# One core, attention and a 64-expert layer: side work of VectorE and GpSimd re-ordered, the third partial sum loaded in four paced quarters, both closing pairs' products put ahead of the sums

## Chip, cores and metric

One core of a Trainium2 chip runs the whole program. The metric is device time in microseconds (us), median of the runs: 539.53 us before, from three runs between 539.12 and 539.80. In texts and rows PE is TensorE, DVE is VectorE, ACT is ScalarE, POOL is GpSimd and SP is SyncE, which here only issues DMAs; PEld is PE's weight load.

## What is computed

```
x = x + attn(layernorm(x))        # 2048 tokens of 256, 16 heads of 16, window 32, 16 global tokens
h = layernorm(x)
scores = softmax(h @ gate_w.T);  topk_w, topk_idx = top_k(scores, 6)     # 64 experts
buf[e, pos] = h[token]                                  # at most C = 384 places for each expert
eo = (silu(buf @ w_gate.T) * (buf @ w_up.T)) @ w_down.T
y[token] += eo[e, pos] * weight
x = x + y + (silu(h @ sh_gate.T) * (h @ sh_up.T)) @ sh_down.T            # shared part, width 352
```

attn adds a residual and a layer norm of its own. All data are float32.

## The kernel before, in words

The tokens are 16 tiles of 128. Each engine has its own instruction stream, written by hand in the functions of its block, and waits on semaphores; nothing re-orders a stream later.

**Attention** runs as a software pipeline, `steps(step)`: in step s tile a = s is projected, tile b1 = s - 1 scored (PE line 683), b2 = s - 2 multiplied with the values, c = s - 3 gets its residual (`residual(c)`), and d1 = s - 4 and d2 = s - 5 go through the router. `moments(q)` takes mean and variance of a piece of x on VectorE (1, 3, 4, 4 and 4 tiles, `PIECES`); `norms` and `residual_norms` make scales of them on GpSimd. `global_values()` copies the values of the 16 global tokens into the four `VW` buffers, eight copies on VectorE. For each tile c, VectorE writes `veps`, GpSimd raises it to the power -0.5 (`root(c)`, line 1917), and VectorE then writes the normalised rows `XR` (`rows(c)`, line 1511), which PE turns (line 696) in the step after.

**The store of expert rows.** GpSimd scatters each tile's rows, six indirect DMAs per tile (line 1952), into the DRAM tensor `expert_rows`, which must be zero first. The zeros are written by 24 DMAs of 1088 KB each (`zero_piece`, line 478), eight for each third t = 0, 1, 2 of the tensor, on the same GpSimd queue. Tile d2 = t may be scattered only when third t has landed:

```
if d2 < TPE:
    pool.wait_ge(tile_zeroed[d2], 16 * ZN)
```

In one step GpSimd does `root(c)`, then zero pieces, then a copy, a sum `Macc` and the six scatters of tile d2. `order_constants()` fills small constants for the later ranking of the experts.

**Experts.** PE works through the 64 experts in pairs of two; ScalarE writes the weighted results `YE` (line 1318), and GpSimd adds them to one of three DRAM sums with indirect DMAs (line 1967): `acc_b`, `out` and `acc_c`, in turn, up to expert 53 (`LAST_C`); after that `acc_b` for even and `out` for odd experts. A scatter waits until the one before it into the same sum has landed.

**Closing.** SP loads `acc_c` in one DMA of 2 MB into `XB` (line 611), then `acc_b` in quarters into `SMX` (line 614) when GpSimd signals `b_closed`, then `out` in quarters into `XB` (line 618), and stores the result in quarters (line 621). VectorE adds the quarters to `X1` (`add_quarter`, line 1797). The shared part of the last four tiles, two pairs NPAIR = 5 and 6, is computed by PE in the same stretch (lines 838, 849 and 863), with products on VectorE (`tail_product`, line 1790) and sums (`pair_add`, line 1605).

Of the kernel before, what the change touches and what calls it, by code (L numbers as in the profile page):

```python
# [33 lines left out]
NT = T // P  # L34
# [23 lines left out]
UN = 4  # L58
YS = 6
XS = 6  # L60
LAG = 4
LAST_C = 53
FC = 3
# [7 lines left out]
NORMED = (0, 1, NQ, 2 * NQ)  # L71
# [50 lines left out]
def build(nc, x, glob, ln_s, ln_b, wq, wk, wv, wo, gate, w1, w2, shg, shu, shd, out):  # L122
# [4 lines left out]
    with ExitStack() as ctx:  # L127
# [199 lines left out]
        b_closed, out_closed = sem("b_closed"), sem("out_closed")  # L327
        c_back, b_back, out_back = sem("c_back"), sem2("b_back", 4), sem2("out_back", 4)
# [152 lines left out]
        def _(sp):  # L481
# [88 lines left out]
            with sp.Else():  # L570
# [35 lines left out]
                sp.wait_ge(dn_done, 2 * EX)  # L606

            last = Step(LAST_C)
            sp.wait_ge(y_stored[y_home(last)], last.turn(32, 32, YS))
            sp.wait_ge(dn_done, LAST_C + 2)  # L610
            sp.dma_start(XB[:, :, :], tokens(acc_c, 0, NT)).then_inc(c_back, 16)
            sp.wait_ge(b_closed, 1)
# [13 lines left out]
        def _(pe):  # L626
# [40 lines left out]
            def step(s):  # L667
# [140 lines left out]
                if live(b2):  # L808
                    pe.wait_ge(xt_evac, min(a + 1, NT))
                    if live(c):  # L810
                        pe.wait_ge(aot_evac, c + 1)
                    pe.wait_ge(vw_loaded[b2 % UN], vw_all(b2))
                    if b2 == 0:
                        pe.wait_ge(glob_values, 1)
                    for n in range(RG):
                        pe.wait_ge(pt_evac, RG * b2 + n + 1)
                        for k in range(DC):
                            for e in range(2):
                                h = 8 * k + 2 * n + e
                                for q in range(NB):  # L820
                                    mm = pe.matmul(O_ps[q * BLK:(q + 1) * BLK, h, :],  # L821
                                                   PT[0:NK, n, NB * k + q, e * BLK:(e + 1) * BLK],
                                                   VW[0:NK, b2 % UN, q, h, :], start=True, stop=True)
                        mm.then_inc(pv_done, 1)
# [28 lines left out]
            def pair_down(p):  # L853
# [4 lines left out]
                else:  # L858
                    pe.wait_ge(sh_add, NL + 2 * min(p, NPAIR))
# [228 lines left out]
            def closing():  # L1088
# [3 lines left out]
                pair_gate(NPAIR + 1)  # L1092
                pair_down(NPAIR)
                pair_up(NPAIR + 1, pair_halves())
                pair_down(NPAIR + 1)
# [276 lines left out]
        def _(dve):  # L1372
# [40 lines left out]
            def global_values():  # L1413

                dve.wait_ge(glob_done, 2)
                for t in range(UN):
# [107 lines left out]
            def step(s):  # L1524
# [38 lines left out]
                if b1 == 0:  # L1563
                    global_values()
                    moments(2)
                if b1 == 1:
                    moments(3)
                    moments(4)
                if b1 == 2:
# [222 lines left out]
            def closing():  # L1792
# [7 lines left out]
                dve.wait_ge(c_back, 16)  # L1800
                for k in range(4):
                    add_quarter(k, XB, 1 + k)
                tail_product(NPAIR)
                for k in range(4):
                    dve.wait_ge(b_back[k], 16)
                    add_quarter(k, XA, 5 + k)
                tail_product(NPAIR + 1)
# [3 lines left out]
                pair_add(NPAIR)  # L1811
                pair_add(NPAIR + 1)
# [15 lines left out]
        def _(pool):  # L1828
# [55 lines left out]
            norms(2 * NQ, 2 * NQ)  # L1884
            residual_norms(0, NQ)
            residual_norms(NQ, NT - NQ)
            for k in range(ZN):
                zero_piece(pool, 1, k).then_inc(tile_zeroed[1], 16)
# [22 lines left out]
            def step(s):  # L1911
# [9 lines left out]
                if s == LF + 3:  # L1921
                    order_constants()
                if c * 2 in range(ZN):
                    for k in (2 * c, 2 * c + 1):
# [6 lines left out]
                if live(d2):  # L1931
# [17 lines left out]
                    for k in range(TOPK):  # L1949
                        if c == NT - 1 and k == TOPK // 2:  # L1950
# [3 lines left out]
                                                oob_is_err=False).then_inc(slot_stored[d2 % UN], 16)  # L1954

# [50 lines left out]
            last_b = Step(EX - 2)  # L2006
            pool.wait_ge(y_stored[y_home(last_b)], last_b.turn(32, 32, YS))
            pool.sem_inc(b_closed, 1)
# [38 lines left out]
```

## Time and profile before

| | |
|---|---|
| median of three runs | 539.53 us |
| the profiled execution | 542.53 us, of which the span of the trace is 540.7 us |
| PE busy | 504.5 us, 93% of the span |
| DVE, ACT, POOL busy | 363.2, 295.3 and 334.2 us |
| DMA share, first nine fortieths of the span | 0.8 to 0.9 and over |
| PE's share of the chain that ended last | 52% |

Busy time is a union over instructions; the span is the profiled execution from its first to its last instruction. The median of the runs is 3.00 us below the profiled execution. Times in the rows are counted from the start of the span.

### The profile page before, as it was taken

What the parts mean: (1) busy time and instruction counts of PE and PEld (TensorE: products, weight loads), DVE (VectorE), ACT (ScalarE), POOL (GpSimd) and SP (SyncE); (2) the same over time, 40 slices, a digit from 0 to 9 for tenths busy, and PEclk for the clock granted to TensorE, in tenths of its full rate; (3) what the DMA queues carried; (4) which work ended last, traced back from release to release, by engine and by line L of the source; (5) the groups of instructions that cost most, each with busy time, mean ns of one, the idle gap of its engine ahead of it and who ended that gap; (6) DMA issues with size and microseconds to landing.
All of it is one profiled execution on the core that took longest, in us unless ns stands there. A gap on an engine that the chain in (4) does not pass through costs nothing.

```text
span 540.7 us, 13610 instructions
## 1 busy us (share of the span) xinstructions
PE 504.5 (93%) x4267; PEld 436.6 (81%) x4267; DVE 363.2 (67%) x1118; ACT 295.3 (55%) x899; POOL 334.2 (62%) x362
## 2 busy tenths in 40 slices
PE   7799999989999979899999999999999999999833
PEld 6698999878889969678888988888888888888722
DVE  3885788998998997675746556555565665556336
ACT  3697878997999973112243544554454454444300
POOL 4554246675666567870067768778888777776820
PEclk8997999997998988999999999999999999999976
DMA  8999999993222322227879999999999999987488
GB/s 284 386 357 364 404 403 381 351 375 119 89 96 103 97 84 96 94 107 239 246 173 234 251 254 247 257 252 275 247 261 285 265 270 242 257 190 164 51 234 263
DMA packets 72754, 126.35 MB, mean 234 GB/s; under 512 B 11329, under 2 KB 50049, under 8 KB 69601
## 3 DMA queue, kind: packets, MB, share of 16 engines
q1 hardware_dynamic: 46384, 65.57, 39.0%
q0 software_dynamic: 23616, 52.72, 36.2%
q10 hardware_dynamic: 2672, 7.09, 3.6%
q8 instruction: 37, 0.61, 0.4%
q14 instruction: 45, 0.36, 0.2%
HBM read 60.95 MB, written 62.32 MB: 228 GB/s over the span
## 4 chain that ended last, share of the span: by engine, by line
PE 52%; DMA 3%; issue 1%; DVE 1%; POOL 0%; SPq 0%; ACT 0%; POOLq 0%; DVEq 0%; ACTq 0%
PE PS L1012 17%; PE PS L1025 10%; PE PS L1016 8%; PE PS L1034 6%; PE PS L999 4%; PE PS L863 3%; PE PS L849 2%; DMA SMX<-acc_b 1%; DMA out<-YE,dest 1%; PE PS L838 1%; DMA acc_b<-YE,dest 1%; DVE X L1797 0%; POOL out L1967 0%; SPq L614 0%; ACT YE L1318 0%
## 5 line engine op out<-in xcount | busy, mean ns | idle before, releaser
L1952 POOL DMA_INDIRECT expert_rows<-XR,slot x96 | 95.4, 993 | 59.0 <-PE PS L683 33.1
L1967 POOL DMA_INDIRECT acc_b<-YE,dest x46 | 67.5, 1468 | 50.2 <-ACT YE L1318 39.2
L1318 ACT ACTIVATE YE<-PS,wsel 104x256 f32<-104x256 f32 (+14 forms) x128 | 49.9, 470 | 76.2 <-PE PS L1034 76.2
L1967 POOL DMA_INDIRECT out<-YE,dest x46 | 68.6, 1492 | 21.6 <-issue 10.1
L1742 DVE TENSOR_TENSOR PT<-SL,PS 128x216 f32<-128x216 f32 (+12 forms) x64 | 23.2, 362 | 80.9 <-ACT SL L1305 79.9
L1144 ACT ACTIVATE SMX<-SMX,smax 128x112 f32<-128x112 f32 x256 | 75.0, 387 | 2.5 <-DVE smax L1555 2.5
L1967 POOL DMA_INDIRECT acc_c<-YE,dest x36 | 53.0, 1472 | 14.3 <-issue 8.2
L1733 DVE COPY XET<-PS 128x432 f32<-128x432 f32 (+12 forms) x64 | 36.5, 572 | 12.9 <-PE PS L999 11.9
L1305 ACT ACTIVATE SL<-PS 128x216 f32<-128x216 f32 (+12 forms) x64 | 21.6, 337 | 41.4 <-PE PS L1012 40.8
L1541 DVE SCALAR_TENSOR_TENSOR SMX<-PS,mask 128x448 f32<-128x448 f32 x64 | 35.3, 613 | 6.3 <-PE PS L683 6.3
L750 PE MATMUL PS<-ident,SMX 128*112 128x128 f32 x240 | 35.7, 295 | 2.7 <-ACT SMX L1144 2.6
L1012 PE MATMUL PS<-XET,W 128*128 128x256 f32 (+9 forms) x192 | 37.4, 338 | 0.0
L1153 ACT COPY PT<-PS 112x512 f32<-112x512 f32 x64 | 34.7, 591 | 2.0 <-PE PS L750 1.7
L1750 DVE TENSOR_TENSOR PT<-SL,PS 48x104 f32<-48x104 f32 (+14 forms) x128 | 33.4, 261 | 3.2 <-ACT SL L1307 0.3
L1012 PEld LDWEIGHTS PS<-XET,W 128*128 128x128 f32 x192 | 30.8, 190 | 4.2 <-issue 3.6
L750 PEld LDWEIGHTS PS<-ident,SMX 128*112 128x112 f32 x240 | 28.9, 145 | 5.2 <-issue 3.2
L1555 DVE TENSOR_REDUCE smax<-SMX 128x8 f32<-128x896 f32 x32 | 33.1, 1073 | 0.0
L1307 ACT ACTIVATE SL<-PS 48x216 f32<-48x216 f32 (+12 forms) x64 | 21.1, 330 | 20.7 <-PE PS L1016 20.1
L821 PE MATMUL PS<-VW,PT 112*64 112x17 f32 x960 | 30.9, 211 | 1.0 <-ACT PT L1153 1.0
L821 PEld LDWEIGHTS PS<-VW,PT 112*64 112x64 f32 x960 | 29.3, 138 | 2.9 <-ACT PT L1153 1.1
L683 PE MATMUL PS<-KW,QT 32*128 32x112 f32 x512 | 27.5, 281 | 0.2
L683 PEld LDWEIGHTS PS<-KW,QT 32*128 32x128 f32 x512 | 24.4, 186 | 1.1 <-ACT KW L1170 0.4
(242 smaller groups left out, 1165.0 us busy)
## 6 DMA issues: line engine op xcount, KB each, us to landing
expert_rows<-zero POOLq DMA_DIRECT2D x24, 1088.0 KB, 15.9
W<-in_w SPq DMA_DIRECT2D x24, 368.0 KB
XB<-in_w SPq DMA_DIRECT2D x15, 368.0 KB, 3.9
SMX<-in_w SPq DMA_DIRECT2D x15, 368.0 KB
XG<-expert_rows SPq DMA_DIRECT2D x18, 204.0 KB, 4.0
XG<-expert_rows SPq DMA_DIRECT2D x14, 238.0 KB, 4.5
W<-in_w SPq DMA_DIRECT2D x24, 128.0 KB
VS<-expert_rows SPq DMA_DIRECT2D x10, 238.0 KB, 4.7
```

The source lines that it names most:

```text
L683: mm = pe.matmul(S_ps[:, g, NB * k + w, :], QT[r, b1 % 2, k, w].rearrange("p e q -> p (e q)"), KW[r, b1 % 2, k, w, :], start=True, stop=True)
L750: mm = pe.transpose(PT_ps[:, n, k, :], SM[:, b2 % 2, NJ * n + k, :], ident[:, :])
L821: mm = pe.matmul(O_ps[q * BLK:(q + 1) * BLK, h, :], PT[0:NK, n, NB * k + q, e * BLK:(e + 1) * BLK], VW[0:NK, b2 % UN, q, h, :], start=True ...
L1012: mm = pe.matmul(PS[:, 2 + q, u * MAIN:u * MAIN + n], W1S[j][:, d, u * P:(u + 1) * P], XET[:, q, d, 0:n], start=(d == 0), stop=(d == DC - 1))
L1016: mm = pe.matmul(PS[0:W1C - 2 * P, TAIL[q], 0:n], W1S[j][:, d, 2 * P:W1C], XET[:, q, d, 0:n], start=(d == 0), stop=(d == DC - 1))
L1025: pe.matmul(PS[0:h, 5 + t, c], HE[:, e.slot, 0, t * h:(t + 1) * h], W2S[j][:, 0, :], start=opens, stop=False)
L1144: i = act.activation(SM[:, b % 2, h], SM[:, b % 2, h], ACT.Exp, bias=smax[:, b % 2, h:h + 1])
L1318: act.mul(YE[0:h, y_home(e), t, :], PS[0:h, 5 + t, e.odd * D:(e.odd + 1) * D], wsel[0:h, home(e), t:t + 1]).then_inc(y_ready, 1)
L1541: dve.scalar_tensor_tensor(out=sm, in0=sp_, scalar=SM_SCALE, in1=mk, op0=ALU.mult, op1=ALU.add).then_inc(s_read, 1)
L1733: dve.tensor_copy(XET[:, e.odd, :, 0:n], PS[:, e.odd, :].rearrange("p (c n) -> p c n", c=DC)[:, :, 0:n]).then_inc(et_evac, 1)
L1952: pool.indirect_dma_start(rows, bass.IndirectOffsetOnAxis(ap=slot[:, d2 % UN, k:k + 1], axis=0), XR[:, d2 % UN, :], None, bounds_check=EX ...
L1967: pool.indirect_dma_start(target, bass.IndirectOffsetOnAxis(ap=dest[0:h, home(e), t:t + 1], axis=0), YE[0:h, y_home(e), t, :], None, bound ...
```

## The change

Four edits, and what goes with them:

1. VectorE. `global_values()` is cut in two calls, one `VW` buffer in step 1 and three in step 2. `moments(2)` and `moments(3)` both stand in step 2, `moments(4)` in step 3 ahead of `clear()`.
2. GpSimd. `norms` goes in groups of four tiles; `residual_norms(0, NQ)` stands between them. The eight pieces of third 1 are issued in step 3 behind `root(0)` and no longer before the steps. The pieces of third 2 come in steps 4 to 7, two in each, before in steps 3 to 6. `order_constants()` moves from step 9 to step 4, behind the rest of that step.
3. `acc_c` is loaded in four quarters, each behind a count of finished experts (55, 57, 59, 59), each with a semaphore of its own; SP waits itself for the last scatter into `acc_b`.
4. The closing on VectorE: both pairs' products and the first pair's sum stand ahead of the `acc_b` sums. PE's closing order stays.

```diff
+C_BACK = (LAST_C + 2, LAST_C + 4, LAST_C + 6, LAST_C + 6)
-NORMED = (0, 1, NQ, 2 * NQ)
+NORMED = (0, 1, NQ, 2 * NQ, 3 * NQ)
...
-            sp.wait_ge(dn_done, LAST_C + 2)
-            sp.dma_start(XB[:, :, :], tokens(acc_c, 0, NT)).then_inc(c_back, 16)
-            sp.wait_ge(b_closed, 1)
+            for k, n in enumerate(C_BACK):
+                sp.wait_ge(dn_done, n)
+                sp.dma_start(XB[:, k * NQ:(k + 1) * NQ, :], tokens(acc_c, k * NQ, NQ)).then_inc(c_back[k], 16)
+            last_b = Step(EX - 2)
+            sp.wait_ge(y_stored[y_home(last_b)], last_b.turn(32, 32, YS))
...
-                    if b2 == 0:
-                        pe.wait_ge(glob_values, 1)
+                    if b2 < 2:
+                        pe.wait_ge(glob_values, b2 + 1)
...
                 if b1 == 0:
-                    global_values()
+                    global_values(0, 1)
+                if b1 == 1:
+                    global_values(1, UN)
                     moments(2)
-                if b1 == 1:
                     moments(3)
+                if b1 == 2:
                     moments(4)
-                if b1 == 2:
                     clear()
...
                 dve.wait_ge(d2_done, NPAIR)
-                dve.wait_ge(c_back, 16)
                 for k in range(4):
+                    dve.wait_ge(c_back[k], 16)
                     add_quarter(k, XB, 1 + k)
                 tail_product(NPAIR)
+                for p in range(NPAIR + 1, NPAIR + NTP):
+                    if p > NPAIR + 1:
+                        dve.wait_ge(d2_done, p - 1)
+                    tail_product(p)
+                    pair_add(p - 1)
                 for k in range(4):
                     dve.wait_ge(b_back[k], 16)
                     add_quarter(k, XA, 5 + k)
-                tail_product(NPAIR + 1)
                 for k in range(3):
                     dve.wait_ge(out_back[k], 16)
                     add_quarter(k, XB, 9 + k)
-                pair_add(NPAIR)
-                pair_add(NPAIR + 1)
+                pair_add(NPAIR + NTP - 1)
...
             norms(NQ, NQ)
-            norms(2 * NQ, 2 * NQ)
             residual_norms(0, NQ)
+            norms(2 * NQ, NQ)
+            norms(3 * NQ, NQ)
             residual_norms(NQ, NT - NQ)
-            for k in range(ZN):
-                zero_piece(pool, 1, k).then_inc(tile_zeroed[1], 16)
...
-                if s == LF + 3:
-                    order_constants()
-                if c * 2 in range(ZN):
-                    for k in (2 * c, 2 * c + 1):
+                if c == 0:
+                    for k in range(ZN):
+                        zero_piece(pool, 1, k).then_inc(tile_zeroed[1], 16)
+                if (c - 1) * 2 in range(ZN):
+                    for k in (2 * c - 2, 2 * c - 1):
                         zero_piece(pool, 2, k).then_inc(tile_zeroed[2], 16)
...
+                if c == 1:
+                    order_constants()
...
-            last_b = Step(EX - 2)
-            pool.wait_ge(y_stored[y_home(last_b)], last_b.turn(32, 32, YS))
-            pool.sem_inc(b_closed, 1)
             landed(2)
             pool.sem_inc(out_closed, 1)
```

GpSimd's stream at the end of the set-up and in steps 3 and 4, before (`rt` and `res_scale` belong to `residual_norms` of 12 tiles, `rstd` is `root(c)`):

```order
L1859 TENSOR_SCALAR rt<-mv 128x12
L1860 TENSOR_TENSOR rt<-rt,power 128x12 [waits cst]
L1861 TENSOR_TENSOR res_shift<-neg,rt 128x12 [waits cst]
L1862 TENSOR_SCALAR res_scale<-rt 128x12
L478 DMA expert_rows<-zero 64x2x2176 x8
L1917 TENSOR_TENSOR rstd<-veps,power 128x1 [waits var_ready]
L478 DMA expert_rows<-zero 64x2x2176 x2
```

and with the change, from the norms of the last four tiles on:

```order
L1859 TENSOR_SCALAR vt<-mv 128x4 [waits var1_ready]
L1860 TENSOR_SCALAR neg<-mv 128x4 [waits cst]
L1861 TENSOR_TENSOR scale<-vt,power 128x4
L1862 TENSOR_TENSOR shift<-neg,scale 128x4 [waits cst]
L1868 TENSOR_SCALAR rt<-mv 128x12
L1869 TENSOR_TENSOR rt<-rt,power 128x12 [waits cst]
L1870 TENSOR_TENSOR res_shift<-neg,rt 128x12 [waits cst]
L1871 TENSOR_SCALAR res_scale<-rt 128x12
L1925 TENSOR_TENSOR rstd<-veps,power 128x1 [waits var_ready]
L479 DMA expert_rows<-zero 64x2x2176 x8
L1925 TENSOR_TENSOR rstd<-veps,power 128x1 [waits x2_ready,var_ready]
```

`root(0)` now stands ahead of the eight DMAs of third 1, and still behind the norms of the last four tiles and the 12-tile residual norms.

GpSimd in step 7, from `root(4)` to `root(5)`, before:

```order
L1917 TENSOR_TENSOR rstd<-veps,power 128x1 [waits x2_ready,var_ready]
L1929 COPY XR<-token 128x1
L1936 TENSOR_TENSOR Macc<-Macc,M 128x64 [waits macc_ready,m_ready,pos_done]
L1952 DMA expert_rows<-XR,slot 24576x272 [waits token_ready,wts_ready,s_done,slot_ready,tile_zeroed2]
L1952 DMA expert_rows<-XR,slot 24576x272 x5
```

and with the change:

```order
L1925 TENSOR_TENSOR rstd<-veps,power 128x1 [waits x2_ready,var_ready]
L479 DMA expert_rows<-zero 64x2x2176 x2
L1938 COPY XR<-token 128x1
L1945 TENSOR_TENSOR Macc<-Macc,M 128x64 [waits macc_ready,m_ready,pos_done]
L1961 DMA expert_rows<-XR,slot 24576x272 [waits token_ready,wts_ready,s_done,slot_ready,tile_zeroed2]
L1961 DMA expert_rows<-XR,slot 24576x272 x5
```

The last two pieces of third 2 are now issued in the step whose scatters wait for third 2.

VectorE in the closing, from the third `acc_b` quarter to the end, before (`SG<-TH,PS` is the second pair's product, `X<-PS,res_shift,X` the sum of a pair's tile):

```order
L1797 TENSOR_TENSOR X<-X,SMX 128x1024 [waits b_back2,summed]
L1797 TENSOR_TENSOR X<-X,SMX 128x1024 [waits b_back3,summed]
L1790 TENSOR_TENSOR SG<-TH,PS 128x512 [waits u2_done,th2_ready,summed]
L1790 TENSOR_TENSOR SG<-TH,PS 128x256 [waits u2_done,th2_ready]
L1797 TENSOR_TENSOR X<-X,XB 128x1024 [waits out_back0]
L1797 TENSOR_TENSOR X<-X,XB 128x1024 [waits out_back1,summed]
L1797 TENSOR_TENSOR X<-X,XB 128x1024 [waits out_back2,summed]
L1605 SCALAR_TENSOR_TENSOR X<-PS,res_shift,X 128x256 [waits d2_done,summed]
L1605 SCALAR_TENSOR_TENSOR X<-PS,res_shift,X 128x256
L1605 SCALAR_TENSOR_TENSOR X<-PS,res_shift,X 128x256 [waits d2_done]
L1605 SCALAR_TENSOR_TENSOR X<-PS,res_shift,X 128x256
L1797 TENSOR_TENSOR X<-X,XB 128x1024 [waits out_back3,sh_add]
```

and with the change, from the first pair's sum on, right behind the second pair's product:

```order
L1611 SCALAR_TENSOR_TENSOR X<-PS,res_shift,X 128x256 [waits d2_done]
L1611 SCALAR_TENSOR_TENSOR X<-PS,res_shift,X 128x256
L1803 TENSOR_TENSOR X<-X,SMX 128x1024 [waits b_back0]
L1803 TENSOR_TENSOR X<-X,SMX 128x1024 [waits b_back1,summed]
L1803 TENSOR_TENSOR X<-X,SMX 128x1024 [waits b_back2,summed]
L1803 TENSOR_TENSOR X<-X,SMX 128x1024 [waits b_back3,summed]
L1803 TENSOR_TENSOR X<-X,XB 128x1024 [waits out_back0,summed]
L1803 TENSOR_TENSOR X<-X,XB 128x1024 [waits out_back1,summed]
L1803 TENSOR_TENSOR X<-X,XB 128x1024 [waits out_back2,summed]
L1611 SCALAR_TENSOR_TENSOR X<-PS,res_shift,X 128x256 [waits d2_done,summed]
L1611 SCALAR_TENSOR_TENSOR X<-PS,res_shift,X 128x256
L1803 TENSOR_TENSOR X<-X,XB 128x1024 [waits out_back3,sh_add]
```

The second product and the first pair's sum moved ahead of the four `acc_b` sums; one pair sum instead of two stands between the third and the last `out` sum.

## Rows read from the trace of the kernel before

**Rows 1.** The page's head:

```profile
span 540.7 us, 13610 instructions
```

**Rows 2.** Timeline, steps 3 and 4: start us, us, engine line op, [idle before <-releaser]:

```profile
38.96 0.40 DVE L1561 TENSOR_SCALAR XN<-X,scale,shift 128x256 f32<-128x256 f32 x1
...
40.30 4.98 POOL L478 DMA_DIRECT2D expert_rows<-zero  x8
...
46.00 0.41 DVE L1511 TENSOR_SCALAR XR<-X,mv,rstd 128x256 f32<-128x256 f32 x1 [4.51 <-POOL rstd L1917]
...
58.18 0.26 DVE L1520 RECIPROCAL rden<-PS 128x16 f32<-128x16 f32 x1 [1.12 <-PE PS L821]
```

**Rows 3.** Table of stretches: length, busy us of each engine, granted clock, DMA share, GB/s:

```profile
24.86:26.68 1.82, 1.11 (x6) 1.15 (x7) 1.82 (x4) 1.41 (x6) 1.64 (x4) 0.66 1.02 421
29.23:30.93 1.70, 1.70 (x18) 1.70 (x17) 1.70 (x10) 1.70 (x7) 0.00 (x0) 1.00 0.98 383
37.11:40.37 3.26, 3.26 (x23) 3.00 (x24) 3.16 (x10) 3.23 (x10) 3.02 (x5) 1.00 0.65 251
95.00:107.00 12.00, 11.95 (x198) 10.84 (x194) 11.29 (x33) 11.42 (x41) 7.40 (x11) 1.00 0.99 360
122.11:128.30 6.19, 6.19 (x22) 5.30 (x23) 4.64 (x8) 4.62 (x14) 4.67 (x6) 0.54 0.45 151
```

**Rows 4.** Timeline of PE, the scores of three tiles in steps 9 to 11:

```profile
107.37 2.11 PE L683 MATMUL PS<-KW,QT 32*128 32x112 f32 x32
118.64 1.69 PE L683 MATMUL PS<-KW,QT 32*128 32x112 f32 x32
133.52 1.69 PE L683 MATMUL PS<-KW,QT 32*128 32x112 f32 x32
```

**Rows 5.** Timeline of POOL, steps 6 to 8:

```profile
81.67 1.34 POOL L478 DMA_DIRECT2D expert_rows<-zero  x2
...
95.17 0.59 POOL L1917 TENSOR_TENSOR rstd<-veps,power 128x1 f32<-128x1 f32 x1
...
99.19 1.05 POOL L1952 DMA_INDIRECT expert_rows<-XR,slot  x1 [3.04 <-PE PS L683]
...
106.65 0.59 POOL L1917 TENSOR_TENSOR rstd<-veps,power 128x1 f32<-128x1 f32 x1
```

**Rows 6.** Line 478 in 81.0:83.2 us, issue to landing of those two zero pieces:

```profile
DMA to landing us min/median/max: 9.1/10.9/12.7
```

**Rows 7.** Timeline of DVE, POOL and PE, steps 8 to 10:

```profile
108.83 0.41 DVE L1511 TENSOR_SCALAR XR<-X,mv,rstd 128x256 f32<-128x256 f32 x1
...
117.54 1.84 DVE L1484 TENSOR_SCALAR over<-place 128x6 f32<-128x6 f32 x1
...
118.39 0.95 POOL L1892 MEMSET YE<- 128x1024 f32 x1
...
122.11 0.69 PE L696 MATMUL PS<-ident,XR 128*128 128x128 f32 x2 [1.77 <-DVE XR L1511]
```

**Rows 8.** Line 1967 in 484.6:484.7 us, issue to landing of expert 55's second scatter:

```profile
DMA to landing us min/median/max: 7.2/7.2/7.2
```

**Rows 9.** Timeline of POOL, ACT and SP, experts 57 to 63:

```profile
492.71 1.43 POOL L1967 DMA_INDIRECT out<-YE,dest  x1 [2.52 <-DVE dest L1723]
493.23 1.55 ACT L1318 ACTIVATE YE<-PS,wsel 96x256 f32<-96x256 f32 x4 [2.35 <-PE PS L1034]
...
516.51 1.44 POOL L1967 DMA_INDIRECT out<-YE,dest  x1 [0.30 <-issue]
516.93 2.42 SPq L614 DMA_DIRECT2D SMX<-acc_b  x4
```

**Rows 10.** Timeline of DVE and PE, the end:

```profile
528.82 3.73 DVE L1797 TENSOR_TENSOR X<-X,XB 128x1024 f32<-128x1024 f32 x3
528.96 5.34 PE L863 MATMUL PS<-shd_s,SG 128*128 128x256 f32 x12 [11.21 <-DVE SG L1790]
...
535.24 1.22 DVE L1797 TENSOR_TENSOR X<-X,XB 128x1024 f32<-128x1024 f32 x1
```

More of the change, by code:

```diff
@@ L326, in build @@
         y_stored = sem2("y_stored", YS)
-        b_closed, out_closed = sem("b_closed"), sem("out_closed")
-        c_back, b_back, out_back = sem("c_back"), sem2("b_back", 4), sem2("out_back", 4)
+        out_closed = sem("out_closed")
+        c_back, b_back, out_back = sem2("c_back", 4), sem2("b_back", 4), sem2("out_back", 4)
         summed, out_stored = sem("summed"), sem("out_stored")
@@ L606, in _ @@
                 sp.wait_ge(dn_done, 2 * EX)
+                sp.wait_ge(out_closed, 1)
             last = Step(LAST_C)
             sp.wait_ge(y_stored[y_home(last)], last.turn(32, 32, YS))
-            sp.wait_ge(dn_done, LAST_C + 2)
-            sp.dma_start(XB[:, :, :], tokens(acc_c, 0, NT)).then_inc(c_back, 16)
-            sp.wait_ge(b_closed, 1)
+            for k, n in enumerate(C_BACK):
[3 more added lines that the diff above has]
+            sp.wait_ge(y_stored[y_home(last_b)], last_b.turn(32, 32, YS))
             for k in range(4):
@@ L858, in pair_down @@
                 else:
-                    pe.wait_ge(sh_add, NL + 2 * min(p, NPAIR))
+                    pe.wait_ge(sh_add, NL + 2 * max(min(p, NPAIR), p - 1))
                 hid, ps = pair_home(p)
@@ L1091, in closing @@
                 pair_up(NPAIR, pair_halves())
[L1092 to L1095, printed above, removed]
+                for p in range(NPAIR + 1, NPAIR + NTP):
+                    pair_gate(p)
+                    pair_down(p - 1)
+                    pair_up(p, pair_halves())
+                pair_down(NPAIR + NTP - 1)
             with pe.If(full < 1):
@@ L1411, in _, with global_values @@
             dve.memset(zero[:, :], 0.0).then_inc(zero_ready, 1)
-            def global_values():
+            def global_values(first, end):
                 dve.wait_ge(glob_done, 2)
-                for t in range(UN):
+                for t in range(first, end):
                     for k in range(NB):
@@ L1799, in closing @@
                 dve.wait_ge(d2_done, NPAIR)
-                dve.wait_ge(c_back, 16)
                 for k in range(4):
+                    dve.wait_ge(c_back[k], 16)
                     add_quarter(k, XB, 1 + k)
                 tail_product(NPAIR)
+                for p in range(NPAIR + 1, NPAIR + NTP):
+                    if p > NPAIR + 1:
+                        dve.wait_ge(d2_done, p - 1)
+                    tail_product(p)
+                    pair_add(p - 1)
                 for k in range(4):
```

## Prediction

> **What bounds the kernel now.** I read the page first: of a span of 540.7 us [rows 1] PE is busy for most, and the chain that ended last runs through PE to the end of the experts and through DMA and VectorE behind them. So a delay that reaches PE in the attention steps, or VectorE in the closing, is paid in full, and nothing in between gives it back: no later wait is for a fixed time. The table of stretches and the timeline then show three places where PE is made to wait, and these are what the change touches.
>
> In step 3 VectorE stands still for 4.51 us in front of `rows(0)`, because GpSimd is busy issuing eight zero DMAs (40.30, 4.98 us) before it can do `root(0)` [rows 2]. In step 9 VectorE's small `over`, 6 elements wide, takes 1.84 us, ending when GpSimd's memset of `order_constants` ends (118.39 + 0.95); PE then waits 1.77 us for the rows [rows 7], and its granted clock is 0.54, near the lower of its two levels (1.2 of 2.4 GHz), for the next 6 us [rows 3]. From 118.64 the next scores come 14.88 us later, against 11.27 us for the step before [rows 4]. In the closing PE idles 11.21 us until the second pair's product, which stands behind the `acc_b` sums on VectorE; VectorE in turn waits for PE's last products before its last sum at 535.24 [rows 10].
>
> Between 95 and 107 us the DMA engines are full (share 0.99, 360 GB/s) [rows 3]. That decides the largest term below.
>
> **The change part by part.** All sums are against the profiled execution; its 542.53 us are 3.00 above the median, and I carry differences over to the median. About 0.2%, 1.1 us, is what a measurement here can tell from no change.
>
> *Step 2 and 3, VectorE and GpSimd: +0.6.* The six copies and `moments(2)` no longer stand ahead of the scores' evacuation in step 2. ScalarE is busy nearly throughout there and takes up most of that; I count -0.3. In step 3 `moments(4)`, as long as a `moments` call before (1.70 [rows 3]), now follows the normalisation that ends at 39.36 [rows 2]: 41.06. Behind it, on GpSimd, come the norms of four tiles, 1.82, and the 12-tile residual norms, 3.26 [rows 3], and only then `root(0)`: 41.06 + 1.82 + 3.26 = 46.14, against 45.28 before, when the zero issues ended [rows 2]. The stall in front of `rows(0)` keeps its size: what is late next is the norms instead of the issues. That is +0.9, less 0.3. Bounds: -1.0, if PE's shorter single wait leaves its clock high for a step; +1.5, if the residual, 1.7 us later behind `moments(4)`, holds ScalarE's copy and the next scores by as much.
>
> *Third 1 of the zeros* is issued some 6 us later. Its scatters come in step 6, three steps on, behind third 0's: nothing waits for it. But the DMA engines lose those 6 us, so the queue will be no shorter later.
>
> *Step 7, the last two pieces of third 2: +10.5.* Before, they were issued at 81.67, a step ahead of their scatters; the second, issued some 0.67 later, landed 12.7 us after that [rows 5, 6], 13.4 us behind the pair's start. Now the pair follows `root(4)`, at 95.17 + 0.59 = 95.76, and the very next scatters need all of third 2. In the same place of the step, behind six scatters on the same queue and beside ScalarE's fill of another sum, I take the same 13.4 us: 109.2. Before, those scatters started at 99.19, waiting for PE's scores only [rows 5]: +10.0. GpSimd's queue is in order, and `root(5)` stands behind the six scatters: 106.65 [rows 5] becomes 116.65, its end 117.24, and `rows(5)` moves from 108.83 [rows 7] to 117.3, +8.5. VectorE has everything else of that step done; PE waits for the rows. Then comes what step 10 showed: after the wait, from the rows' turn at 122.11 [rows 7] to the next scores at 133.52 [rows 4], 11.4 us, against 9.4 from the end of `rows(5)` (109.24) to 118.64 without a wait. Another +2.0. The low bound is a pair that has the engines to itself: two pieces of 1088 KB, 2.23 MB at 360 GB/s [rows 3], are 6.2 us behind the issue's end at 97.1, so 103.3; then `root(5)` is at 110.8, `rows(5)` at 111.4, and the term is 2.6 + 2.0 = +4.6. Nothing at all would need a landing by 99.19, 3.4 us behind the pair's start, which the same bandwidth excludes. The high bound is +13, if the fills beside it take a further fifth of 13.4 us. I take 10.5, since the pair at 81.67 is the nearest row in place, queue and company.
>
> The Trainium skill (DMA: Bandwidth & Descriptors, Queues, rings and completion order) says that a ring's descriptors are taken in order and that each engine goes round the queues that have work. By that rule the pair waits behind the scatters and shares with the fill; this trace agrees, with 9.1 and 12.7 us for two pieces.
>
> *`order_constants` from step 9 to step 4: -3.6.* The step at 118.64 falls from 14.88 to 11.27 [rows 4]. In step 4 the same memset stands beside `rows(1)`, behind which VectorE has 1.12 us of idle time until PE's products end [rows 2]; a delay of even 1.84 would pass it by 0.7, on rows that PE turns only when its scores are done. I count nothing; bounds 0 and +3.6, the price in step 9.
>
> The Trainium skill (SBUF — State Buffer, SBUF: two separate sides) says that VectorE and GpSimd share a port pair, held for a whole instruction, the loser blocked. By that rule the memset costs in any step where a VectorE instruction of the kind meets it, and the move into step 4 would bring back up to 1.84 us there. The 1.84 us of `over` agree with it.
>
> *`acc_c` in quarters: -1.6.* Expert 57's scatter was issued 2.52 us behind the end of the one before, where 0.30 is the usual gap [rows 9]. The profile names a `dest` of VectorE, but that one belongs to a later expert; expert 55's scatter into the same sum was issued near 484.7 and landed 7.2 us later, 491.9 [rows 8], while the 2 MB load ran. With a quarter or two in flight instead, 2.2 us can go. From there GpSimd issues without a break up to 516.51 [rows 9]. But ScalarE has the next pair's `YE` only from 493.23 [rows 9], so I count 1.6; bounds 0 and -2.2. The later quarters are hidden by the experts that are left.
>
> *SP's own wait: -0.3.* Its first load followed GpSimd's last issue (516.51) by 0.42 [rows 9], and the hop through GpSimd goes. Bounds 0 and -0.4.
>
> *Closing order: -1.8.* PE's last products (528.96, 5.34 us [rows 10]) now run right after its earlier ones, since their input is ready before the `acc_b` quarters land. On VectorE the three `out` sums end at 528.82 + 3.73 = 532.55; one pair sum of two instructions, 0.9, follows, then the last sum at 533.45 against 535.24 [rows 10]. The sums cannot start much earlier than 528.8, because their loads have only just landed.
>
> Sum: 0.6 + 10.5 - 3.6 - 1.6 - 0.3 - 1.8 = +3.8, so 546.3 for the profiled execution and **543.3** for the median. The bounds of the terms that stay within this case give 540.6 to 546.
>
> **Rivals.**
>
> A. *The pair lands quickly.* For it: 13.4 us is from another step, and the last scatters before it are nearly drained. Against it: the share of 0.99. With +4.6 in place of +10.5 the sum is -2.1: 537.4. It decides from a landing before about 105.4 us, 3.8 ahead of 109.2, where the sum crosses zero.
>
> B. *No stall at all in step 7* (PE's scores still end last), or step 3 gains as well: without the term -6.7, with step 3 at its low bound -8.3: 532.8 to 531.2. The bandwidth speaks against it.
>
> C. *The closing gives only its order.* GpSimd's wait at expert 57 stays or returns at a later scatter, as the quarters sent last meet the scatters there. For it: the last two quarters together are half the old load. Then +5.4: 544.9.
>
> D. *`order_constants` does not do what its move says*: its stall only changes place, to step 4. +7.4: 546.9. Against it: the 1.12 us of idle time in that step. The rule of the Trainium skill (SBUF — State Buffer, SBUF: two separate sides) on the port pair, named above, speaks for it.
>
> **How the numbers follow.** Forecast 0.52, A 0.20, B 0.11, C 0.12, D 0.05. The range takes in the forecast's bounds, C and A whole and a part of B: 534 to 546.5. Faster by over 0.2%: B, nearly all of A, 0.30. Within: the rest of A and the lowest end of the forecast, 0.12. Slower: 0.58. As cases of both signs matter, the forecast's own range is 540.6 to 546.
>
> **What would show it.** In the profile of the changed kernel: GpSimd's first scatter of tile 2 waits some 10 us behind the two zero issues in step 7, with a DMA as releaser, and VectorE's `rows(5)` shows an idle time of about 8 us with `rstd` as releaser; after it PE's granted clock is at its lower level for some 6 us. `rows(0)` still waits 3 to 5 us for `rstd`. The step after 118 us (shifted) is near 11 us, with no 1.8 us `over`. The scatter of expert 57 follows with a gap near 0.3, and PE's last products show no idle time of 11 us before them. The forecast is wrong if the first scatter of tile 2 starts within 4 us of its old place, or if the closing shortens by more than 6 us.

## The result, and the profile after

| | before | changed |
|---|---|---|
| median, same chip, four runs each | 539.66 us (539.12 to 539.85) | 547.82 us (545.60 to 548.81) |
| ratio of the changed kernel to before | | 1.0147, 95% interval 1.0115 to 1.0179 |
| the profiled execution's span | 540.7 us [rows 1] | 547.1 us |

The changed kernel is slower by 8.2 us. The forecast was slower by 3.8, and 547.8 lies above the range.

The page's head of the changed kernel:

```profile
span 547.1 us, 13621 instructions
```

Where the time went is read first from PE's scores, one instruction group per tile. Timeline of PE, changed kernel, tiles 7 to 10 (start us, us, engine line op):

```profile
97.08 1.69 PE L687 MATMUL PS<-KW,QT 32*128 32x112 f32 x32
107.89 2.42 PE L687 MATMUL PS<-KW,QT 32*128 32x112 f32 x32
129.49 1.69 PE L687 MATMUL PS<-KW,QT 32*128 32x112 f32 x32
140.07 1.69 PE L687 MATMUL PS<-KW,QT 32*128 32x112 f32 x32
```

From 107.89 the next scores come 21.60 us later, where before it was 11.27; the step behind it takes 10.58, where before it was 14.88 [rows 4]. The first is the stall of step 7, the second the step that `order_constants` has left. GpSimd's timeline of the changed kernel shows the first:

```profile
82.19 1.32 POOL L479 DMA_DIRECT2D expert_rows<-zero  x2
...
96.19 1.33 POOL L479 DMA_DIRECT2D expert_rows<-zero  x2
109.87 1.09 POOL L1961 DMA_INDIRECT expert_rows<-XR,slot  x1 [11.89 <-PE PS L687]
...
117.42 0.59 POOL L1925 TENSOR_TENSOR rstd<-veps,power 128x1 f32<-128x1 f32 x1
```

The pair that stood at 81.67 is now at 96.19, and tile 2's first scatter, 3.04 us behind its predecessor before [rows 5], has 11.89 us of idle time. The name of the releaser misleads: the scores it names began at 107.89, and a profile puts a wait for several semaphores down to one. The landing of line 479 in 86 to 100 us, and who waited in 95 to 130 us (us in total, times, longest), of the changed kernel:

```profile
DMA to landing us min/median/max: 7.4/9.8/12.2
```

```profile
DVE XR L1516 <- POOL rstd L1925: 9.4, 1, 9.4
...
PEld PS L700 <- DVE XR L1516: 8.6, 1, 8.6
```

The second piece, sent some 0.67 us behind 96.19, landed at 109.1, and the scatter follows at 109.87. From there the chain is GpSimd's queue, `rstd`, VectorE's rows, PE.

The table of stretches of the changed kernel (length, busy us of each engine, granted clock, DMA share, GB/s):

```profile
40.00:45.00 5.00, 3.71 (x94) 3.29 (x90) 1.18 (x4) 4.50 (x16) 4.61 (x8) 0.97 0.15 42
...
110.00:119.00 9.00, 0.63 (x6) 0.33 (x4) 0.75 (x3) 0.37 (x2) 7.28 (x10) 0.50 1.02 374
119.00:129.00 10.00, 10.00 (x103) 9.17 (x102) 8.42 (x25) 8.03 (x24) 6.49 (x9) 0.79 0.81 278
```

Two things stand there. PE idles through 110 to 119 and its granted clock is 0.50, the lower of its two levels, and 0.79 in the ten us behind. And the DMA engines, whose share was 0.73 in 40 to 45 us before, now nearly stand still there, 0.15, until third 1's pieces are issued from 44.86.

The last `YE` and the scatters of experts 58 and 59 before, POOL and ACT, which [rows 9] does not show:

```profile
496.19 1.43 POOL L1967 DMA_INDIRECT acc_b<-YE,dest  x1 [0.30 <-DMA out<-YE,dest]
...
499.66 1.87 POOL L1967 DMA_INDIRECT out<-YE,dest  x1 [0.30 <-issue]
...
504.64 1.55 ACT L1318 ACTIVATE YE<-PS,wsel 92x256 f32<-92x256 f32 x4 [3.16 <-PE PS L1034]
```

The closing of the changed kernel, POOL, ACT, SP, DVE and PE, answering to these and to [rows 9, 10]:

```profile
496.89 1.43 POOL L1978 DMA_INDIRECT out<-YE,dest  x1 [0.76 <-issue]
...
500.93 1.43 POOL L1978 DMA_INDIRECT acc_b<-YE,dest  x1 [0.88 <-ACT YE L1323]
...
506.43 2.09 POOL L1978 DMA_INDIRECT out<-YE,dest  x1 [2.33 <-ACT YE L1323]
508.82 2.22 POOL L1978 DMA_INDIRECT out<-YE,dest  x1 [0.30 <-issue]
510.59 1.55 ACT L1323 ACTIVATE YE<-PS,wsel 92x256 f32<-92x256 f32 x4 [3.16 <-PE PS L1038]
...
523.49 1.43 POOL L1978 DMA_INDIRECT out<-YE,dest  x1 [0.30 <-issue]
...
524.17 2.64 SPq L618 DMA_DIRECT2D SMX<-acc_b  x4
...
524.27 2.86 PE L867 MATMUL PS<-shd_s,SG 128*128 128x256 f32 x12 [0.58 <-DVE SG L1796]
530.19 1.23 DVE L1803 TENSOR_TENSOR X<-X,SMX 128x1024 f32<-128x1024 f32 x1 [5.19 <-DMA SMX<-acc_b]
...
541.69 1.22 DVE L1803 TENSOR_TENSOR X<-X,XB 128x1024 f32<-128x1024 f32 x1
```

The wait at expert 57 (2.52 us before) is down to 0.76, and 2.33 us stand at expert 59 instead. Counted back from the last `YE`, expert 58's first scatter comes at 9.66 us, before at 8.45, and expert 59's at 4.16, before at 4.98: the gain of 1.21 us at 57 is there at 58, where the scatter waits for its `YE`, and is gone at 59. PE's last products lost their 11.21 us of idle time. From the last `YE` (it starts at 510.59; before at 504.64) the end is 36.5 us away, before it was 36.1: the closing gained nothing.

The spans differ by 6.4 us, and they divide like this: to the first scores -1.6 (they start anywhere between 12.3 and 14.6 us in the executions of this study, so nothing is read from it); tile 0's scores to tile 10's +8.17; to the last `YE` -0.60; from there to the last scatter's issue +1.03; to the end -0.58.

### The profile page after: what moved, and what is told of

The parts are those of the page before. It is cut to its first block and busy times, and to the rows that moved or that the text cites. A ratio compares the mean times of both kernels' runs of the same rounds, so it can differ in the third digit from the quotient of the medians.

```text
span 547.1 us, 13621 instructions
## 1 busy us (share of the span) xinstructions
PE 503.2 (92%) x4267; PEld 435.8 (80%) x4267; DVE 361.6 (66%) x1118; ACT 295.3 (54%) x899; POOL 334.6 (61%) x366
## 5 line engine op out<-in xcount | busy, mean ns | idle before, releaser
L1739 DVE COPY XET<-PS 128x432 f32<-128x432 f32 (+12 forms) x64 | 36.6, 572 | 12.7 <-PE PS L1003 11.9
```

Of the source, the lines that this page charges most:

```text
L1739: dve.tensor_copy(XET[:, e.odd, :, 0:n], PS[:, e.odd, :].rearrange("p (c n) -> p c n", c=DC)[:, :, 0:n]).then_inc(et_evac, 1)
```

## The experiments

In these runs single executions of one kernel lie up to 5.4 us from their median (the kernel before: 534.9 to 541.9). So the medians stand here against before on the same chip, each with its ratio and the 95% interval of the ratio, and the traces' distances beside them; every trace is one execution. The prediction's 0.2% for what can be told from no change was too fine: the intervals here reach 0.25% to 0.6% to either side.

**1. Third 2's pairs back in steps 3 to 6 (against the changed kernel), and late alone (against before).**

```
-                if (c - 1) * 2 in range(ZN):
-                    for k in (2 * c - 2, 2 * c - 1):
+                if c * 2 in range(ZN):
+                    for k in (2 * c, 2 * c + 1):
```

> The changed kernel with the four pairs of third 2's zero pieces one step earlier again (steps 3 to 6). My theory, that the last pair's landing in step 7 is what costs: GpSimd's first scatter of tile 2 waits for PE's scores and no longer for a DMA, rows(5) waits under 1 us for rstd, scores 8 to 9 are 11 to 11.5 us apart instead of 21.6, and the time falls by 10 us to about 537.5. Rival, that the queue is too full in any step once third 1 is issued 6 us later: a stall of some 5 us or more stays and the time is 541 or higher.

Measured: 545.36 against 537.90 (ratio 1.0105, 1.0044 to 1.0167). My theory fell. Timeline of POOL, and the landing of the pair (line 479 in 82 to 84 us):

```profile
47.80 6.19 POOL L479 DMA_DIRECT2D expert_rows<-zero  x10
...
82.89 1.33 POOL L479 DMA_DIRECT2D expert_rows<-zero  x2
...
108.14 1.06 POOL L1961 DMA_INDIRECT expert_rows<-XR,slot  x1 [10.79 <-DMA expert_rows<-zero]
```

```profile
DMA to landing us min/median/max: 20.2/22.0/23.8
```

The pair was sent a whole step earlier and landed at about the same time: it takes 23.8 us where 12.7 was the figure before [rows 6]. The same stretches of this kernel say why:

```profile
40.00:45.00 5.00, 4.41 (x79) 4.19 (x77) 4.02 (x20) 3.11 (x10) 2.49 (x6) 1.00 0.03 10
45.00:50.00 5.00, 4.38 (x54) 4.09 (x52) 2.01 (x6) 3.45 (x14) 4.85 (x8) 0.58 0.35 125
```

In 35 to 50 us the engines moved 2.4 MB here (346, 10 and 125 GB/s in 5 us each) and 4.8 MB before (320, 272, 376). Third 1 is late by that, and third 2 stands behind it in the queue: the pair of 67.71 took 21.1 and 24.1 us to land as well. In the changed kernel, with 3.3 MB in the same 15 us and each pair a step later, the pair of 82.19 landed in 8.0 and 11.2 us; there the queue had caught up before the last pair was sent.

The same edit the other way round, on the kernel before:

> The kernel before with nothing changed but third 2's pairs, each one step later. My theory: the same stall of 9 to 10.5 us in step 7, so about 549 to 550. The rival, that the stall also needs the later issue of third 1: a shorter stall or none, 540 to 545.

Measured: 544.06 against 537.90 (1.0108, 1.0058 to 1.0157), some 6 us and not the 9 to 10.5 that I expected. Third 1 was early here (39.02), the engines' share was 0.85 to 1.02 from 35 to 50 us, and yet:

```profile
92.94 1.31 POOL L478 DMA_DIRECT2D expert_rows<-zero  x2
104.64 1.19 POOL L1952 DMA_INDIRECT expert_rows<-XR,slot  x1 [9.91 <-DVE slot L1490]
```

So the late pair is enough by itself, and so is the late third 1.

**2. Third 1 early, with the pairs late and early.** Its eight pieces go ahead of the last four tiles' norms, where GpSimd waits for VectorE's moments.

```
             norms(2 * NQ, NQ)
+            for k in range(ZN):
+                zero_piece(pool, 1, k).then_inc(tile_zeroed[1], 16)
             norms(3 * NQ, NQ)
...
-                if c == 0:
-                    for k in range(ZN):
-                        zero_piece(pool, 1, k).then_inc(tile_zeroed[1], 16)
```

> The changed kernel with third 1's eight zero pieces issued ahead of the last four tiles' norms, where GpSimd has nothing to do, some 8 us earlier; third 2's pairs stay in steps 4 to 7. My new theory, that the zeros' landing is set by the time for which the DMA engines stood still at 37 to 47 us and not by the step of the last pair: the engines stay at a share near 1 there, the last pair (issued near 94) lands some 8 us behind its issue, at 102 to 103, the wait in front of tile 2's scatters falls from 11.9 to 4 to 6 us, and the time by 4 to 6 us against the changed kernel. The rival, the prediction's own reason (the last pair's step alone): the wait stays above 9 us and the time within 2 us of the changed kernel.

Measured: 545.28 against 538.29 (1.0145, 1.0092 to 1.0197). The theory of the idle engines alone fell as well. Stretches of this kernel, POOL's rows, and the landing (line 479 in 94 to 96 us):

```profile
40.00:45.00 5.00, 3.56 (x90) 3.19 (x86) 1.08 (x4) 4.59 (x16) 4.61 (x7) 0.98 1.01 402
...
75.00:85.00 10.00, 10.00 (x145) 9.64 (x145) 8.37 (x28) 9.60 (x32) 6.63 (x10) 1.00 0.59 213
85.00:95.00 10.00, 10.00 (x122) 9.23 (x118) 8.63 (x24) 7.80 (x24) 6.79 (x8) 1.00 1.00 379
```

```profile
107.86 1.09 POOL L1960 DMA_INDIRECT expert_rows<-XR,slot  x1 [11.31 <-PE PS L687]
```

```profile
DMA to landing us min/median/max: 6.7/9.2/11.6
```

The queue had run so empty that the share was 0.59 at 75 to 85 us, and the pair of 94.76 still took 11.6 us. The share is back at 1.00 before it is sent, and the pair before it, of 80.76, had landed in 8.6 us: what it competes with is the traffic of that step and not zeros left over, above all ScalarE's fill of `out`, 2 MB, issued at 95.18 and landed 14.3 us later.

> The same with third 2's pairs a step earlier as well (steps 3 to 6). New theory: third 1 and third 2 are then both through before tile 2's scatters (last landing near 93), no wait for a DMA there, and the time is 8 to 11 us below the changed kernel, 1 to 3 below before. The rival, that the pairs alone decide: as e1_zeros_back.

Measured: 536.88 against 538.29 (0.9967, 0.9942 to 0.9993), as expected. The scatter waits 3.03 us for PE's scores, as before. The six cases side by side (the wait is the idle time of tile 2's first scatter; landing that of the last zero piece from its own issue; scores from tile 7's to tile 9's):

| | third 1 issued | last pair | landing | wait | scores 7 to 9 |
|---|---|---|---|---|---|
| before | 40.3 | 81.7 | 12.7 | 3.04 | 22.06 |
| e7 | 36.1 | 81.9 | 10.0 | 3.03 | 23.33 |
| e2 | 39.0 | 92.9 | 10.2 | 9.91 | 29.88 |
| e6 | 34.4 | 94.8 | 11.6 | 11.31 | 31.19 |
| e1 | 47.8 | 82.9 | 23.8 | 10.79 | 29.70 |
| changed | 44.9 | 96.2 | 12.2 | 11.89 | 32.41 |

Measured from e7's 23.33, either lateness costs 6 to 8 us by itself and both together 9, since the scatter waits for the last piece whatever made it late. By time, the changed kernel with its third 1 early (e6, 1.0145) cannot be told from the changed kernel (1.0147).

**3. root(0) ahead of the residual norms** (on top of e7):

```
-            residual_norms(NQ, NT - NQ)
...
+                if c == 0:
+                    residual_norms(NQ, NT - NQ)
```

> The same with the residual norms of tiles 4 to 15 issued behind root(0) instead of ahead of it. If rows(0)'s wait for rstd is on the path, it goes from some 3.5 us to under 1 us and the time falls by another 1 to 3 us. The rival, that PE's scores in step 4 wait for VectorE's own work by then: within 0.7 us of the kernel without it.

Measured: 534.10 against 538.29 (0.9928, 0.9901 to 0.9955), 2.8 us below e7. `rows(0)` still waits 2.21 us, not under 1, but tile 3's scores are followed by tile 4's after 10.46 us, against 15.07 in e7 and 13.79 in the changed kernel. PE has 2.5 us of idle time between the two in e7 and 0.2 in e8: the norms in front of `root(0)` were on the path. The other three kernels with `root(0)` ahead show no idle time of PE there and 11.69 (e10), 11.68 (e11) and 13.15 us (e9), at a granted clock of 0.85, 0.85 and 0.75 against e8's 1.00; what differs between the four is the clock. With those steps shorter, tile 2's first scatter waits 4.59 us for the zeros again: the DMA engines are what a further gain would meet there.

**4. order_constants alone, twice, and put back.**

```
-                if s == LF + 3:
-                    order_constants()
...
+                if c == 1:
+                    order_constants()
```

> The kernel before with order_constants moved alone, from step 9 to step 4. The prediction's term: the step that begins at about 118.6 falls from 14.9 to 11.3 us and nothing is paid in step 4, so 3.6 us faster than before. The rival, that rows(1) in step 4 pays beside the memset and that the two runs of before in this study differ in that step by more than it costs: 0 to 1.5 us faster.

> The kernel of e3_constants_alone once more, since its time (no difference) and its trace (steps 8 and 9 together 22.9 us against 25.5 in the two closing experiments) do not agree. If the trace of the step tells the time: 2 us faster than before, some 536 to 537. If the first time stands: within 0.7 us of before.

Measured: 538.07 against 538.29 (1.0009, 0.9978 to 1.0039) and 537.44 against 537.81 (0.9987, 0.9958 to 1.0016): no difference that can be told, and 3.6 us is excluded both times (at most 1.2 and 2.3 by the intervals). Steps 8 and 9 together are 22.9 and 22.7 us in the two traces, so the stall is gone from there (26.2 before, 25.5 in e4 and in e5, which leave `order_constants` in step 9). Part of it comes back in step 4; of the first of the two, POOL and DVE:

```profile
53.26 0.96 POOL L1892 MEMSET YE<- 128x1024 f32 x1
53.41 0.95 DVE L1511 TENSOR_SCALAR XR<-X,mv,rstd 128x256 f32<-128x256 f32 x1
```

The rows take 0.95 us there instead of 0.41, inside VectorE's slack: 0.57 us of idle time still follow. In the second run, as in the changed kernel, the step from tile 4's to tile 5's scores is 14.42 us instead of 12.82, but that is PE's clock and no wait. The first stretch of this step, of the changed kernel and of the first run:

```profile
56.96:62.23 5.27, 5.27 (x54) 5.07 (x51) 4.76 (x8) 3.73 (x13) 1.20 (x22) 0.68 1.01 392
```

```profile
54.83:58.50 3.67, 3.67 (x53) 3.56 (x51) 3.16 (x7) 3.61 (x13) 1.21 (x22) 1.00 1.01 391
```

PE is busy throughout both; the granted clock is 0.68 in one and 1.00 in the other, and that makes the 1.60 us. Why it fell there, with PE busy, in two of the nine executions that have `order_constants` in step 4, is not shown. And the price in step 9 was not the same in every execution. `over` took 1.84 us before [rows 7]; of e4 and of e2, where it began later against the memset:

```profile
116.27 1.39 DVE L1484 TENSOR_SCALAR over<-place 128x6 f32<-128x6 f32 x1
```

```profile
122.33 0.30 DVE L1484 TENSOR_SCALAR over<-place 128x6 f32<-128x6 f32 x1
```

Put back into step 9, on top of e8:

> The kernel of e8_root_ahead with order_constants put back from step 4 into step 9. The prediction's term says 3.6 us slower than e8; its trace of one execution against those of two others with order_constants in step 9 (26.2 and 25.5 us for steps 8 and 9 together, 22.9 without it) says 2 to 3 us. The rival, that the stall is hidden in most executions, as e3_constants_alone gave no difference: within 0.7 us of e8.

Measured: 537.73 against 539.04 (0.9969, 0.9936 to 1.0002); in the same batch the two kernels below, with `order_constants` in step 4, had 535.05 and 534.15. There it is worth 2 to 3.6 us by ratios and medians, though both differ from e9 in the load of `acc_c` too. Its trace does not show these in step 9 (11.36 us for that step; e8, without `order_constants` there, has 11.81). It shows 118.1 us from tile 0's to tile 10's scores against 112.8 to 114.4 in e8, e10 and e11, and most of that lies in steps ahead of step 9, at a granted clock of 0.75 and 0.76. Why the edit pays there and not on the kernel before stays open.

**5. The closing's order alone, and acc_c's quarters alone** (both on the kernel before):

```
                 tail_product(NPAIR)
+                tail_product(NPAIR + 1)
+                pair_add(NPAIR)
                 for k in range(4):
                     dve.wait_ge(b_back[k], 16)
                     add_quarter(k, XA, 5 + k)
-                tail_product(NPAIR + 1)
...
-                pair_add(NPAIR)
                 pair_add(NPAIR + 1)
```

> The kernel before with the closing's new order alone (both pairs' products and the first pair's sum ahead of the acc_b sums). The prediction's term: PE's 11.2 us of idle time before its last products goes, the last sum starts 1.8 us earlier, 537.8. The rival from the profile after, that the landing of the out loads sets the end whatever PE does: within 0.7 us of 539.6.

Measured: 537.83 against 537.90 (0.9988, 0.9958 to 1.0018); the time can't tell 1.8 us from nothing. From the last scatter's issue to the end it is 23.07 us, before 24.19: 1.1 us, not 1.8. The end of DVE's timeline of e4:

```profile
512.93 1.43 POOL L1967 DMA_INDIRECT out<-YE,dest  x1 [0.30 <-issue]
...
525.34 1.23 DVE L1797 TENSOR_TENSOR X<-X,XB 128x1024 f32<-128x1024 f32 x1 [0.28 <-DMA XB<-out]
...
526.79 1.22 DVE L1797 TENSOR_TENSOR X<-X,XB 128x1024 f32<-128x1024 f32 x1 [0.23 <-DMA XB<-out]
528.29 1.23 DVE L1797 TENSOR_TENSOR X<-X,XB 128x1024 f32<-128x1024 f32 x1 [0.27 <-DMA XB<-out]
...
530.46 1.23 DVE L1797 TENSOR_TENSOR X<-X,XB 128x1024 f32<-128x1024 f32 x1
```

The three `out` sums, back to back before [rows 10], now each wait a quarter of a us for their load: they run at the pace at which the quarters land.

The quarters alone:

```
-            sp.wait_ge(dn_done, LAST_C + 2)
-            sp.dma_start(XB[:, :, :], tokens(acc_c, 0, NT)).then_inc(c_back, 16)
+            for k, n in enumerate(C_BACK):
+                sp.wait_ge(dn_done, n)
+                sp.dma_start(XB[:, k * NQ:(k + 1) * NQ, :], tokens(acc_c, k * NQ, NQ)).then_inc(c_back[k], 16)
```

> The kernel before with acc_c in paced quarters alone (one after expert 55, one after 57, two after 59). The prediction's term: the 2.5 us wait at expert 57's scatter goes and the time falls by 1.6 to about 538. The rival (C): the wait only moves on to expert 59's scatter, which now shares the queues with the last two quarters, 2.3 us there, and the time stays within 0.7 us of 539.6.

Measured: 540.64 against 537.90 (1.0021, 0.9988 to 1.0055): no gain, as rival C had it. POOL's rows of e5, expert 57's second scatter and expert 59's first, and the landing of the former (line 1969 in 490.0 to 490.2 us):

```profile
490.11 1.43 POOL L1969 DMA_INDIRECT out<-YE,dest  x1 [0.30 <-issue]
...
497.88 1.95 POOL L1969 DMA_INDIRECT out<-YE,dest  x1 [2.77 <-ACT YE L1320]
```

```profile
DMA to landing us min/median/max: 6.6/6.6/6.6
```

It landed at 496.71, and the scatter into the same sum follows 1.17 us behind; before, at expert 57, the distance is 0.84 (491.87 to 492.71). In e8 the landing takes 6.1 us, to 491.24, and expert 59's scatter stands at 492.12. The last two quarters were sent at 490.0 and 490.4 in e5 and landed by 496.2, right beside that scatter; one sent behind the whole load, which landed at 494.0, took 3.3 us (before, 494.45). So in e5 and e8 the wait at 59 is the wait of 57 again, for a scatter that the last two quarters slowed; of the changed kernel the trace does not have that landing. The `YE` and the `dest` that the profile names there belong to a later pair.

> The kernel of e8_root_ahead with acc_c loaded whole again behind expert 55, as in the kernel before; the rest of the closing stays. The prediction's term says 1.6 us slower. My theory now: the wait only changes place, to expert 57's scatter and back to some 2.4 us in one piece, and the distance from the last YE to the last scatter's issue falls from 13.0 to 13.4 us in the quartered closings to 11.8: 0 to 1.5 us faster, or no change that can be measured against e8, where that distance is already 11.6.

> The kernel of e8_root_ahead with the last quarter of acc_c one pair of experts later (one quarter each behind experts 55, 57, 59 and 61). If two quarters in one go are what makes a scatter wait for the one before it, the wait of 1.2 to 2.8 us at expert 59's scatter into out falls below 1 us and the distance from the last YE to the end shortens by 0.5 to 1.5 us. The rival, that any quarter in flight beside a scatter holds up the next: the wait moves to expert 61's scatter and nothing is gained.

```
-C_BACK = (LAST_C + 2, LAST_C + 4, LAST_C + 6, LAST_C + 6)
+C_BACK = (LAST_C + 2, LAST_C + 4, LAST_C + 6, LAST_C + 8)
```

Measured: whole 535.05 (0.9927, 0.9899 to 0.9955), spread 534.15 (0.9924, 0.9890 to 0.9959), both against 539.04; with e8's 0.9928 the three cannot be told apart by time. By the traces:

| | last YE to last scatter | from there to the end | wait at 57 | at 59 |
|---|---|---|---|---|
| before: whole, old order | 11.87 | 24.19 | 2.52 | - |
| e4: whole, new order | 11.77 | 23.07 | 2.38 | - |
| e10: whole, new order | 11.67 | 23.06 | 2.96 | - |
| e5: quarters, old order | 13.40 | 23.71 | 0.93 | 2.77 |
| changed: quarters, new order | 12.90 | 23.61 | 0.76 | 2.33 |
| e8: quarters, new order | 11.61 | 23.09 | - | 1.23 |
| e11: spread, new order | 10.88 | 23.49 | - | - |

(a dash: the gap is 0.50 us or less). Removing the wait at 57 brings expert 58's first scatter 1.2 us forward, as far as its `YE` allows: it stands 9.66 to 9.95 us ahead of the last `YE` with quarters, 8.45 before and 8.03 in e10. The wait at 59 takes that back. Where it was 1.2 to 1.9 us (e7, e8, e9), the last scatter came as in the kernels with `acc_c` whole; where it was 2.07 to 2.77 (e1, changed, e5), 1.0 to 1.6 us later; where there was none (e6, e11), 0.6 to 0.9 earlier. Over all that were traced, the first column is 11.67 to 11.87 in six with `acc_c` whole, and 11.13, 11.61, 11.62, 11.62, 12.90, 12.95 and 13.40 in seven with the quarters of the change. One quarter per pair of experts has neither wait and the shortest way, 10.88 in its one trace. The second column is 23.06 to 23.79 in nine executions with the new order and 23.62 to 24.20 in five with the old; the means are 0.6 us apart. In e11 the wait fell as expected, but from the last `YE` to the end it is 34.37 us against 34.70 in e8, and not 0.5 to 1.5 less.

The kernels with third 1 early, the pairs in steps 3 to 6 and `root(0)` ahead (e8, e10, e11) beat both: 0.7% to 0.8% below before.

## Why the prediction was right in kind and wrong in size

| term | forecast | in the trace | alone |
|---|---|---|---|
| steps 2 and 3 (here tile 0's to tile 8's scores) | +0.6 | +2.1 | - |
| step 7, zero pieces | +10.5 | +10.3 | +6 (e2) |
| `order_constants` | -3.6 | -4.3 | -0.2, -0.4 (on e8, by e9: -2 to -3.6) |
| `acc_c` in quarters | -1.6 | +1.0 | +1.5 (e5), -0.7 to +1.5 in all |
| closing order, SP's own wait | -2.1 | -0.6 | -1.1 (e4), -0.6 as a mean |

The rest of the path between makes -0.6. The direction and the largest term held: the landing was forecast at 109.2 and came at 109.1, VectorE's rows waited 9.4 us for `rstd`, and PE's clock was low behind it. Rivals A and B are out.

**The step that failed is the closing**: "The later quarters are hidden by the experts that are left", and with it the 1.6 counted for expert 57's wait. The wait at 57 did go, and 1.21 us of it were there at expert 58; the `YE` that it needs is ready at 493.23 + 1.55 = 494.78 [rows 9], 1.4 us ahead of the old scatter at 496.19, so 1.6 was a little much. But the last two quarters were not hidden: they slowed the landing of expert 57's second scatter (6.1 and 6.6 us in e8 and e5), 2.33 us of wait came at expert 59, as rival C said, and from there GpSimd issues without a break to its last scatter. The term measured +1.0 in place of -1.6. The closing order was mis-sized besides: 1.8 was worked out from VectorE's sums running back to back, and they run at the pace of the loads: 1.1 in e4, and 0.6 with SP's change in the changed kernel. SP's own wait gained nothing there: its first `acc_b` load comes 0.68 us behind the last issue, before 0.42. Together that is 4.15 us of the miss of 4.4, by one trace of each kernel; the other terms' errors nearly cancel. By the means of all traced executions (+0.4 for the quarters, -0.6 for the rest) the closing still misses by 3.5. Rival C had the mechanism, but its time, 544.9, was too low: it priced the moved wait no higher than the old one and kept the order's gain whole.

**Steps 2 and 3** came out past the upper bound: 1.5 us from tile 2's to tile 3's scores, and 0.8 back and 1.6 more in the two steps behind. These two differ as much between other traces, and the 1.6 is PE's clock (experiment 4). `rows(0)` kept its wait (3.73 us), as said. But tile 2's scores to tile 3's take 11.3 us in the changed kernel and in all seven experiments that keep its early order of `moments`, and 9.9 us in before and in the five that do not. VectorE's residual is late behind `moments(4)`, and the copy waits, 1.88 us where before it was 0.29; DVE and ACT of the changed kernel:

```profile
39.94 0.48 DVE L1456 SCALAR_TENSOR_TENSOR X<-X,res_scale,PS 128x256 f32<-128x256 f32 x1
40.50 0.37 ACT L1231 COPY VS<-PS 128x256 f32<-128x256 f32 x1 [1.88 <-DVE X L1456]
```

That was named as the mechanism of the bound, +1.5, and should have been the term: it measured 1.48.

**`order_constants`** fits in this one trace, and not alone: the two runs of it by itself leave at most 2.3 us. So the -4.3 is in part luck: the trace of before had drawn its longest step. The 14.88 us of [rows 4] were the longest of the five executions with `order_constants` in step 9 (10.99 to 13.27 in the others), and the term took them for the rule. Rival D is not what the runs show either: the rows of step 4 were lengthened by 0.54 us and PE did not wait for them.

**Step 7** was right in number and, for the changed kernel, in cause: with third 1 early again the stall stays (e6). But the cause is wider than the text said. "The queue will be no shorter later" was noted of third 1 and priced at nothing; with the pairs early it costs as much as the late pair (e1). For the pair put back alone the forecast's reason promised 10 us, and scores 7 to 9 shortened by 2.7.

The Trainium skill (DMA: Bandwidth & Descriptors, Queues, rings and completion order) says that on each engine descriptors are consumed in ring order, of the rings of SyncE and ScalarE; on GpSimd's queue e1 agrees, with 23.8 us for the last pair behind a late third 1 against 10.0 in e7.

## What to carry to other kernels

A transfer that must have landed by a fixed step can be late for two separate reasons, its own issue and the idle time of the engines ahead of it in the same queue; undoing one shows nothing while the other stands, so test them in all four combinations. Here a wait that was thinned out came back at a later instruction that shares the resource: price the place it goes to, and what is left behind it. A step's price read from one execution is one draw; look at the same step in the other traces before it becomes a term.

## What the runs showed of the hardware

GpSimd's scatters into `out` take 1.43 us to issue, but 2.09 and 2.22 us at 506.43 and 508.82 of the changed kernel, while VectorE's four sums of `acc_c` run (504.73 to 509.7); the kernel before shows 1.87 and 2.22 us at 499.66 and 501.83, with the sums at 499.00 to 504.00.

The memset of `order_constants` had the same effect the other way. In four of the five traces with it in step 9 (before, e4, e5, e9) `over` ends within 0.04 us of the memset's end, whatever its start: 1.84, 1.39, 1.35 and 0.68 us, where 0.17 is its length alone. Before, it began at 117.54, ahead of `root` (117.86 to 118.44) and of the memset (118.39), so 0.85 of the 1.84 us passed before the memset began. The rows took 0.95 us beside it and 0.41 elsewhere.

A scatter with addition into `out` landed 7.9 and 7.2 us behind its issue beside the 2 MB load (before, 482.93 and 484.67), 6.1 and 6.6 us beside the last two quarters (e8, e5), 5.0 and 5.6 us beside the first two (e5, 480.18 and 481.92), and 3.3 us with no load beside it (before, 494.45).
